# Closing a patch with a second small transpose, and a new split of the element-wise work over ACT, DVE and GpSimd

**Profiler page.** One profiled execution on the slowest core, in us unless ns is written; L12 is line 12 of the kernel. 1 busy time (PEld: TensorE's weight loads), 2 busy tenths in 40 slices (PEclk: granted clock), 3 DMA queues, 4 the chain that ended last, 5 costly groups with the idle time before them and its releaser, 6 DMA issues. The chain is left out here.

```text
span 3685.8 us, 94081 instructions
## 1 busy us (share of the span) xinstructions
PE 3146.2 (85%) x35984; PEld 2551.0 (69%) x35984; DVE 2443.9 (66%) x4178; ACT 1651.0 (45%) x2901; POOL 1549.7 (42%) x730
## 2 busy tenths in 40 slices
PE   5999999999999999999757637886778788877877
PEld 4888888888888888888634426665666566656666
DVE  5777777777777777776577445666555556655665
ACT  2121121212112121121156447777777777777776
POOL 3656656566565656656500033332233223322331
PEclk9999999999999999999967759998999899999999
DMA  5011020200202012000198532224232323332222
GB/s 132 21 40 44 21 64 21 64 21 18 66 21 67 18 31 56 19 21 19 53 367 345 209 102 78 77 77 123 68 87 79 106 65 81 83 110 78 77 77 56
DMA packets 132093, 290.90 MB, mean 79 GB/s; under 512 B 28369, under 2 KB 64466, under 8 KB 130770
## 3 DMA queue, kind: packets, MB, share of 16 engines
q1 hardware_dynamic: 112338, 237.76, 22.5%
q10 hardware_dynamic: 18432, 33.56, 2.4%
q0 software_dynamic: 1152, 17.30, 1.1%
HBM read 202.82 MB, written 85.74 MB: 78 GB/s over the span
## 5 line engine op out<-in xcount | busy, mean ns | idle before, releaser
L469 DVE SCALAR_TENSOR_TENSOR prod<-filt,bf,xn 128x512 f32<-128x512 f32 x1024 | 760.5, 748 | 408.2 <-PE filt L531 403.4
L531 PE MATMUL filt<-x_hi,wf_hi 128*128 128x512 f32 x2304 | 903.4, 392 | 4.2 <-POOL x_lo L227 4.2
L531 PE MATMUL filt<-x_hi,wf_lo 128*128 128x512 f32 x2304 | 906.7, 394 | 0.0
L531 PE MATMUL filt<-x_lo,wf_hi 128*128 128x512 f32 x2304 | 900.1, 391 | 0.0
L293 ACT ACTIVATE fu_hi<-fused 128x512 fp32r<-128x512 f32 x128 | 81.0, 632 | 1210.1 <-DVE fused L409 1210.1
L1342 PE MATMUL tps<-ident,xnq 128*126 128x128 f32 x2816 | 437.9, 299 | 189.3 <-ACT xnq L1180 188.9
L1354 PE MATMUL aps<-r_hi,w2u 128*126 128x352 f32 x1536 | 451.4, 365 | 108.8 <-DVE r_lo L1263 63.9
L1195 ACT ACTIVATE cols<-aps,b2u,own 126x352 f32<-126x352 f32 x768 | 434.3, 663 | 219.6 <-DVE cols L1287 218.1
L1274 DVE SCALAR_TENSOR_TENSOR res<-cps,gsel,res 128x192 f32<-128x192 f32 x352 | 146.3, 416 | 564.8 <-PE cps L1367 557.0
L1342 PEld LDWEIGHTS tps<-ident,xnq 128*126 128x126 f32 x2816 | 326.4, 150 | 274.9 <-issue 146.1
L245 POOL TENSOR_TENSOR sums<-prod 128x1024 f32<-128x1024 f32 x128 | 308.1, 2407 | 468.9 <-DVE prod L469 468.9
(11 more groups left out here) (137 smaller groups left out, 3619.3 us busy)
## 6 DMA issues: line engine op xcount, KB each, us to landing
xn<-x SPq DMA_DIRECT2D x32, 1024.0 KB, 12.2
y<-ybuf ACTq DMA_DIRECT2D x128, 256.0 KB, 2.0
ys<-y SPq DMA_DIRECT2D x32, 1024.0 KB, 9.6
xs<-x SPq DMA_DIRECT2D x32, 1024.0 KB, 15.8
r<-rb POOLq DMA_DIRECT2D x8, 2112.0 KB, 11.5
r_lo<-r SPq DMA_DIRECT2D x64, 264.0 KB, 5.0
out<-res SPq DMA_DIRECT2D x128, 120.0 KB
xq<-x SPq DMA_DIRECT2D x64, 168.0 KB, 3.1
```

Source lines behind the costliest of these rows:

```text
L469: dve.scalar_tensor_tensor(prod[:, t, k, :].rearrange("p (h w) -> p h w", w=W), filt[:, (t * K0 + k) % RING, :].rearrange("p (h w) -> p h ...
L531: last = pe.matmul(dst, w(t), v(t), start=(n == 0), stop=(n == len(terms) - 1))
```

**Old kernel.**

- time, median of 3 runs: 3697.92 us (3697.38 to 3700.18)
- the profiled execution: 3687.92 us, span 3685.8 us
- busy share PE / DVE / ACT / POOL: 85% / 66% / 45% / 42%
- stage of the involution: from about 2,000 us to the end, ACT busy 0.4 to 0.7 of it
- transposes L1342, matmuls: 2,816, mean 299 ns, 437.9 us busy, 189.3 us idle ahead
- products L1367, matmuls: 22,528, mean 210 ns, 323.6 us busy, 81.3 us idle ahead
- ACT copies L1209: 704, mean 596 ns

**Task.**

```python
# layer 0: x = x + conv0(group_norm(x)), dynamic 3x3 filters
# layer 1, an involution with K = 7 (x: 8 x 256 x 64 x 64, float32):
v = _gn(x)                                     # group norm
r = relu(batchnorm(einsum('bchw,oc->bohw', v, w1) + b1))
wm = einsum('bchw,oc->bohw', r, w2) + b2       # 16 groups x 49 weights for each pixel
out = (wm * unfold(v, 7) + eps).sum(axis=3)    # 16 channels share a group's weights
x = x + out
```

**Patch.** ACT's `wrap` is gone. After each full transpose TensorE makes a second one of group 1's last 7 elements (64 partitions, 7 columns), which overwrites 7 rows of the second half of the first one's result. Group 1's patches go from DVE to GpSimd; the scaled add of `yq` to `xq` goes from two operations of GpSimd to one of DVE, between the taps and the products; group 0's patches stay on ACT, but all eight pieces come after a unit's last copy. GpSimd's `begin` (the start of `res`) now follows each half's patches.

```diff
@@ gpsimd
-                def add_y(u, h):
...
-                    pool.tensor_tensor(yq[:, r0:r1, :], yq[:, r0:r1, :],
-                                       ynu[:, 0:1].rearrange("p (a b) -> p a b", a=1).to_broadcast([P, r1 - r0, W]),
-                                       ALU.mult).then_inc(y_scaled, 1)
...
-                    pool.tensor_tensor(xq[:, r0:r1, :], xq[:, r0:r1, :], yq[:, r0:r1, :], ALU.add).then_inc(x1_half, 1)
...
+                def normalise(u, h):
+
+                    pool.wait_ge(norm_here, u + 1)
+                    pool.wait_ge(x1_half, 2 * u + (h + 1))
+
+                    positive(pool, t_ready, (u - 1) * TG + T_FREE[h])
+
+                    pool.tensor_tensor(gate[64:P, :], gate[64:P, :], gate[64:P, :], ALU.mult)
+                    for n, to, of in patch_pieces(1, h):
+                        last = pool.tensor_scalar(to, of, abu[64:P, n, 0:1], abu[64:P, n, 1:2], ALU.mult, ALU.add)
+                    last.then_inc(xn_pool, 1)
...
                 with pool.Fori(1, UNITS) as u:
                     for h in range(2):
-                        add_y(u, h)
-                    begin(0, u)
+                        normalise(u, h)
+                        begin(u, h)
@@ scalar
-                def wrap(u, c):
-
-                    if c == 0 or BR * (c - 1) + PR <= SPLIT < BR * c + PR:
-                        act.wait_ge(xn_dve, 2 * u + (1 if c == 0 else 2))
-                    at = PC * BR * c
-                    act.activation(xnq[64:P, :, at:at + K1], xnq[64:P, :, at + PATCH:at + PATCH + K1],
-                                   ACT.Identity).then_inc(wrapped, 1)
...
-                    wrap(u, 0)
                     for n in range(TG):
...
-                        if half == 1 and c + 1 < HB:
-                            wrap(u, c + 1)
...
-                        if after and T_FREE[0] <= n + 1 < T_FREE[0] + 4:
-                            normalise(u + 1, 0, n + 1 - T_FREE[0])
...
                     if after:
-                        for piece in range(4):
-                            normalise(u + 1, 1, piece)
+                        for h in range(2):
+                            normalise(u + 1, h)
@@ vector
+                def add_y(u, h):
+
+                    dve.wait_ge(xq_in[h], u * (16 * QUARTERS) + 16 * QUARTERS)
+                    dve.wait_ge(yq_in[h], u * (16 * QUARTERS) + 16 * QUARTERS)
+                    dve.wait_ge(norm_here, u + 1)
+                    r0, r1 = HALVES[h]
+                    v = xq[:, r0:r1, :]
+                    dve.scalar_tensor_tensor(v, yq[:, r0:r1, :], ynu[:, 0:1], v, op0=ALU.mult,
+                                             op1=ALU.add).then_inc(x1_half, 1)
...
+                    if after:
+                        for h in range(2):
+                            add_y(u + 1, h)
                     k = 0
                     for c in range(HB):
                         add_products(u, c)
-                        if after and c in (2, 3):
-                            for piece in (2 * c - 4, 2 * c - 3):
-                                normalise(u + 1, 0, piece)
-                        if after and c in (7, 8):
-                            for piece in (2 * c - 14, 2 * c - 13):
-                                normalise(u + 1, 1, piece)
@@ tensor
-                    pe.wait_ge(wrapped, u * HB + (c + 1))
                     for half in range(2):
...
                         for m in range(4):
                             last = pe.transpose(tps[0:PATCH, n % 2, P * m:P * m + P],
                                                 xnq[:, 4 * half + m, PC * BR * c:PC * BR * c + PATCH], ident[:, :])
+                            end = PC * BR * c + PATCH
+                            last = pe.transpose(tps[0:K1, n % 2, P * m + 64:P * m + P],
+                                                xnq[64:P, 4 * half + m, end:end + K1], ident[64:P, 64:P])
```

**Estimate beforehand.** TensorE's program was taken to set most of a unit's 44.0 us. About 7 us of waits gained against 80 x 0.23 = 18.4 us lost: net 11 us per unit, some 340 us over 32 units; forecast 4,020 us, range 3,620 to 4,130.

**Outcome.** Run time went up by 28.9%.

The kernel with the change took 4767.65 us (median; 4762.19 to 4771.88), 3699.03 us without it in the same comparison: a ratio of 1.2889, 95% interval 1.2866 to 1.2911. It is slower by 1,069 us, far outside the range.

A forecast was written before the change was run, and what follows sets the result against it.

The forecast's parts named there:

- TensorE's lost waits: In the changed stage, TensorE waits 6.6 us per unit for ACT and 2.1 for DVE; about 7 us credited.
- ACT's patches hidden at the unit's end: ACT's patches, 6.2 us per unit, go to a stretch where ACT idled 4.8 us, which nearly hides them.
- DVE's add hidden behind the taps: DVE's add of x and y falls where DVE waits 10 us for products.
- GpSimd with room to spare: GpSimd has room in the changed stage; no size given.
- the change-over: Between full and small transposes, the array pays for changing shape: a pair takes 0.34 us instead of 0.11.
- 80 pairs: Of 88 transpose pairs per unit, ACT's copies or taps hide perhaps 8; the other 80 cost 18.4 us.
- 0.23 us more per pair: A full and a small transpose take 0.34 us instead of 0.11, if the small shape costs the same.
- The forecast's rival: In the transposes, no change-over cost: small ones 0.05 us each, 3 us per unit gained, about 3,610 us; chance of faster 0.25.

**Why the forecast had the direction and not the size.**

**The main cause.** The change puts a 64-row transpose behind each 128-row one, 88 times per unit, and TensorE loses time at every change between the two shapes. Proof is the order alone: with the same instructions sorted into four full ones and four small ones the kernel took 3683.23 us instead of 4767.65, and with the second transposes on all 128 rows, so that the shape stays, 3684.64. Without second transposes it took 3456.85. They therefore cost 4767.65 - 3456.85 = 1,311 us alternating, but 3683.23 - 3456.85 = 226 us in fours. The traces show where: 0.26 us from a full transpose's start to the small one's and 0.15 us back, where transposes of one shape are 0.11 and 0.06 us apart; and at each change the weight load starts together with its transpose (both at 3000.07 us), where in one shape it runs 0.10 us ahead (3003.10 and 3003.20). The page "TensorEngine Tiling (Array Packing)" of the Trainium skill, section "Key Properties", says that changing the tiling mode drains the engine. The traces fit that, but show the lost time and not the drain itself.

**Right: what is removed.** The forecast credited about 7 us per unit for TensorE's lost waits, with ACT's patches hidden at the unit's end, DVE's add hidden behind the taps, and GpSimd with room to spare. With only the second transposes left out a unit took 37.2 us instead of 44.0, and the kernel gained 236 us, 7.4 us per unit.

**Right in kind, too small: the change-over.** The forecast read its price where transposes and products meet, 0.20 us one way and 0.14 us back, assumed that the 64-row shape costs the same, and got 0.34 us for a pair. The pair took 0.41 us at the full clock. The 0.20 us came back in fours (four full ones, then four small ones): from the last full one of four (3002.98 + 0.66 - 0.27 = 3003.37) to the first small one (3003.57). No run shows why two different changes should cost alike, so that agreement is partly luck. What was missed is the first full transpose behind a change-over: it lasts 0.33 us in the records, 0.06 more than one of a row, and in the alternation every one is the first but the one behind the taps (0.27 us, and 0.20 to the small one). For 80 pairs that is 80 x 0.07 = 6 us per unit, some 180 us in all.

**The step that failed: all prices were taken at the full clock.** The forecast summed 0.23 us more per pair from rows at 2.4 GHz and had no term for the clock. After the change the granted clock is 1.00 in the taps and the first transposes of a unit and 0.50, 1.2 GHz, from some microseconds into the alternation until near the products' end; a pair then takes 0.605 us instead of 0.41, a row of 64 products 1.51 instead of 0.93. In the unit looked at, 77 of 88 pairs were slow, so 77 x 0.195 = 15 us, and six rows of products 6 x 0.58 = 3.5 us, with a little more at the unit's end: about 19 of the unit's 79.1 us. Over 32 units that is some 600 us, an estimate. A second estimate needs no unit: with two change-overs per half row of blocks (four full and four small transposes) the kernel took 3683.23 us and with four 3861.38, so eight at the same clock would take 3861.38 + 2 x 178 = 4,218 us, and 4767.65 is 550 us more. At the full clock the forecast of 4,020 us would have been some 200 us short, not 750; even then the time would lie above the range's upper end of 4,130, for the change-over's missing 0.07 us. Per unit the parts close: -6.8 us of waits, 80 x 0.30 = 24 us of change-overs and 19 us of clock make 36, and 79.1 - 44.0 = 35.1 us was measured. (The forecast's own terms make 11.4 us per unit, or 365 us; it rounded to 340 and wrote 322, too little to matter here.)

**Why the clock fell.** What TensorE did before it fell was to alternate single transposes of two shapes; its records show no gap. With the same transposes in fours the clock was 0.94 from 2500 to 3000 us, in twos (two full, two small, and again) 0.95. So neither the number nor the narrow moving data of the small ones pulls it down, but alternating at each. Nor does a long run of transposes: in twos TensorE did nothing else from 3058.60 to 3070.01 us, at 1.00. From 2250 us on the clock fell 32 times after the change, 27 of them with TensorE busy throughout by its records; in fours it fell 6 times and in twos 7, each time at a wait. The page "TensorE: Matmul & The Clock Gate" of the Trainium skill, section "What's actually happening", says that the gate follows how busy the array has recently been. An array that is emptied at every transpose fits that sentence, but no run here measured the array's activity itself, and that link stays argued.

**The other side.** The forecast's rival was a second transpose without a change-over, a gain of 3 us per unit and about 3,610 us. The nearest form that ran, with the second transposes on all 128 rows, has a pair of 0.22 us and took 3684.64 us against 3692.48 without the change: even without a change-over of shape, little is left of the gain.

**What to carry to other kernels.**

Count changes between matmuls on 128 and on 64 rows, not small matmuls: a small transpose between full ones costs two change-overs, and sorting them by shape gave back 1,084 of 1,311 us here. When a change makes TensorE the limit with a new pattern of work, price the stage at both clock levels (0.41 and 0.605 us per pair here) before settling on a range; a busy share of 1 does not tell which level it will be. And when a change trades waits for work, measure the waits' part alone: here it was a real 236 us, and even the best order tried for the small transposes spent 226 us of it again.

**What the runs showed of the hardware that was not expected.**

- The granted clock went to half while TensorE was 100% busy by its records: 56.70 of 56.70 us at 0.50. A busy share of 1 is no sign of a full clock.
- With two full and two small transposes in turn the clock kept the level that it had: 0.50 from 2984 to 3030 us, behind a wait of 4.24 us, and 1.00 from 3060 to 3140 us, behind taps at 1.00, with the same instructions.
- A transpose with 7 columns of weights and 128 of moving data is no cheaper than a full one: 0.11 us each, and 0.06 us with 64 moving columns on 64 rows.
- Between transposes of one shape the weight load runs ahead of its transpose, by 0.10 us; between a 128-row and a 64-row one it starts with it.
